# Selective scan on one core: states turned back by accumulating transposes, the gate on unturned sums, and a layer norm cut in two

**Profiler page.** One profiled execution on the slowest core, in us unless ns is written; L12 is line 12 of the kernel. 1 busy time (PEld: TensorE's weight loads), 2 busy tenths in 40 slices (PEclk: granted clock), 3 DMA queues, 4 the chain that ended last, 5 costly groups with the idle time before them and its releaser, 6 DMA issues.

```text
span 3731.2 us, 39445 instructions
## 1 busy us (share of the span) xinstructions
PE 3519.6 (94%) x11906; PEld 1917.9 (51%) x11906; DVE 3013.1 (81%) x4951; ACT 1753.0 (47%) x2744; POOL 641.6 (17%) x596
## 2 busy tenths in 40 slices
PE   8999999899999998899999999999999999999887
PEld 4666565544444444443444788655455455455343
DVE  8898988797979797889889876688388388388797
ACT  5877786632333322343443311255155155155297
POOL 2424242243433210133421100000000000000000
PEclk8999999999999999999999999999999999999998
DMA  4323241524342321433444410221021022021000
GB/s 152 120 80 136 69 147 60 197 88 147 98 155 93 135 90 60 176 139 112 149 149 146 158 43 23 103 70 60 21 73 66 21 70 70 20 70 64 31 12 34
DMA packets 91271, 345.83 MB, mean 93 GB/s; under 512 B 11841, under 2 KB 20161, under 8 KB 77793
## 3 DMA queue, kind: packets, MB, share of 16 engines
q1 hardware_dynamic: 61552, 226.90, 17.1%
q0 software_dynamic: 29552, 116.94, 9.3%
HBM read 280.88 MB, written 62.91 MB: 92 GB/s over the span
## 4 chain that ended last, share of the span: by engine, by line
PE 56%; DVE 22%; issue 11%; ACT 6%; DMA 3%; POOL 0%; DVEq 0%; ACTq 0%; POOLq 0%; SPq 0%
PE ps L1192 34%; PE ps L1580 6%; PE ps L1278 3%; PE ps L1411 3%; PE ps L1570 3%; DVE room L1745 2%; PE ps L1463 2%; DVE room L1749 2%; DMA room<-bc_scratch 2%; PE ps L1265 2%; DVE room L1753 1%; DVE stat L1709 1%; DMA kv_stash<-room 1%; DVE stat L2284 1%; DVE room L2280 1%
## 5 line engine op out<-in xcount | busy, mean ns | idle before, releaser
L1192 PE MATMUL ps<-lnT,room 128*128 128x512 f32 x2240 | 990.1, 598 | 22.8 <-DVE room L1967 14.7
L1192 PEld LDWEIGHTS ps<-lnT,room 128*128 128x128 f32 x2240 | 427.5, 192 | 569.2 <-issue 532.5
L1192 PE MATMUL ps<-room 128*128 128x512 f32 (+2 forms) x1824 | 675.8, 526 | 42.8 <-ACT room L1117 17.6
L675 POOL TENSOR_TENSOR idle<-idle 128x1 f32<-128x1 f32 x268 | 465.6, 1737 | 1265.5 <-ACT room L860 431.9
L1192 PEld LDWEIGHTS ps<-room 128*128 128x128 f32 (+1 forms) x1824 | 290.9, 164 | 405.4 <-issue 261.7
L1411 PE MATMUL ps<-room 128*128 128x512 f32 x864 | 377.9, 595 | 6.9 <-DVE room L1919 6.9
L787 ACT ACTIVATE room<-room,small 128x511 f32<-128x511 f32 x256 | 163.6, 710 | 367.8 <-DVE room L1749 367.7
L1815 DVE TENSOR_TENSOR_SCAN room<-room 128x2048 f32<-128x2048 f32 x64 | 283.1, 4424 | 19.6 <-ACT room L850 14.6
L1749 DVE TENSOR_TENSOR_SCAN room<-room 128x2048 f32<-128x2048 f32 x64 | 283.3, 4427 | 6.0 <-DVE room L1745 0.9
L1411 PEld LDWEIGHTS ps<-room 128*128 128x128 f32 x864 | 164.2, 191 | 213.0 <-issue 207.6
L1091 ACT ACTIVATE room<-ps,stat 128x512 f32<-128x512 f32 x256 | 199.0, 777 | 136.2 <-DVE stat L2226 136.2
(11 more groups left out here) (285 smaller groups left out, 5074.9 us busy)
## 6 DMA issues: line engine op xcount, KB each, us to landing
room<-in_ffn SPq DMA_DIRECT2D x16, 2048.0 KB, 10.5
room<-bc_scratch POOLq DMA_DIRECT2D x128, 256.0 KB, 3.6
room<-kv_stash SPq DMA_DIRECT2D x64, 512.0 KB, 3.3
kv_stash<-room POOLq DMA_DIRECT2D x96, 256.0 KB, 2.5
room<-stash POOLq DMA_DIRECT2D x24, 1024.0 KB, 5.3
room<-in_ffn SPq DMA_DIRECT2D x20, 1024.0 KB, 5.3
room<-in_ffn SPq DMA_DIRECT2D x24, 768.0 KB, 5.4
room<-in_ffn SPq DMA_DIRECT2D x12, 1536.0 KB, 8.2
```

The source lines that it names most:

```text
L675: nc.gpsimd.tensor_tensor(idle[:, :], idle[:, :], idle[:, :], ALU.add).then_inc(zeros_added, 1)
L1192: last = nc.tensor.matmul(out, lhsT, rhs, start=(i == 0), stop=(i == len(parts) - 1))
```

**Timings so far.**

- time, median of 3 runs: 3724.23 us (3723.33 to 3727.91)
- the profiled execution: 3732.76 us, span 3731.2 us
- TensorE busy: 3519.6 us (94%)
- VectorE busy: 3013.1 us (81%)
- ScalarE busy: 1753.0 us (47%)
- additions onto the sums, L1278: 512 instructions, 232.6 us busy
- turning of the states, L1265: 1024 instructions, 135.0 us busy
- start of the skip product (L1284) in batches 1 and 2: 233.89 and 407.93 us
- stage 2, first and last exponential (L1053): 1427.7 and 1505.4 us

**Reference program.**

```python
def _L0_xattn_ref(hidden_states, z, ...):            # 4 x 512 x 256 context; z = layernorm(x)
    u = silu(conv(in_proj_w @ hidden_states) + conv_b)     # batch, 512 channels e, 512 tokens l
    dt_lo, Bm, Cm = split(x_proj_w @ u)                    # 16 states n
    delta = softplus(dt_proj_w @ dt_lo + dt_proj_b)
    state = state * exp(delta * A[:, n]) + delta * u * Bm[n]   # scan over the tokens, for each n
    y = sum over n of state * Cm[n]
    y = (y + D * u) * silu(z)
...
x = x + tanh(g_xattn[0]) * _L0_xattn_ref(ctx, _layernorm(x), ...)
x = x + tanh(g_ffn[0]) * _L0_ffn_ref(_layernorm(x), ...)
x = x + tanh(g_xattn[1]) * _L1_xattn_ref(_layernorm(x), ctx, ...)   # softmax(q k) times the normed x
x = x + tanh(g_ffn[1]) * _L1_ffn_ref(_layernorm(x), ...)
```

**Modification.** In stage 0 the copies with the factor C are now turned back while they are added: per state 16 accumulating transposes of 128 x 128 onto sums that lie channels x tokens, where 4 products with the identity of 128 x 512 stood. The skip term D*u is therefore 4 products of 128 x 512 ahead of the first state, where 16 of 128 x 128 followed it. The silu of the normed x is taken unturned, in one instruction, by ScalarE. (With this the gate multiplies position by position of the [128, 2048] arrangement that both have.) The gated result y is then turned by TensorE, copied out by ScalarE and added to x. The second state of the next batch is scanned before that addition to x, and the first state is turned at the end of the batch before. In stage 2 the statistics and roots of the following norm are taken ahead of the row maxima, and the normed rows are written after the probabilities; the last batch of stage 2 norms the first batch of stage 3, which stage 3 did itself.

```diff
 def body(b, last):                                  # TensorE, stage 0
-    for t in range(NT):
-        pe.wait_ge(tile_taken, tile("h", n, t)[0] + 1)
-        mm = nc.tensor.matmul(ps[:, t, :], ident[:, :], hT3[:, t, :], start=(n == 0), stop=(n == DS - 1))
+    for t in range(NT):
+        taken = tile("h", n, t)[0] if n else b * len(BATCH_TILES) + (len(FIRST_TILES) - NT + t)
+        mm = add_h(t, taken, n == DS - 1)
...
+def add_h(t, taken, last):
+    pe.wait_ge(tile_taken, taken + 1)
+    for e in range(NE):
+        mm = nc.tensor.matmul(ps[:, e, t * P:(t + 1) * P], hT3[:, t, e * P:(e + 1) * P], ident[:, :],
+                              start=False, stop=last and t == NT - 1, is_transpose=True)
+    return mm
...
     if n == 0:
         pe.wait_ge(y_ready, b)
+        for e in range(NE):
+            mm = nc.tensor.matmul(ps[:, e, :], diag3[:, e, :], u3[:, e, :], start=True, stop=False)
+        mm.then_inc(Du_summed, 1)
...
-            for t in range(NT):
-                for e in range(NE):
-                    mm = nc.tensor.matmul(ps[:, t, e * P:(e + 1) * P], u3[:, e, t * P:(t + 1) * P],
-                                          diag3[:, e, :], start=False, stop=False)
-            mm.then_inc(Du_summed, 1)
...
-    if n == 10:
-        pe.wait_ge(ln_ready, b + (B * stage + 1))
-        for k in range(NT):
-            i, bank = tile("z", k)
-            free(i)
-            for t in range(NT):
-                mm = nc.tensor.transpose(ps[:, bank, t * P:(t + 1) * P], ln3[:, t, k * P:(k + 1) * P], ident[:, :])
-            mm.then_inc(tile_filled, 1)
...
+    pe.wait_ge(y_ready, b + 1)
+    turn(("y",), z3, tile)
+    if not last:
+        turn_h(DS, b * DS + (DS + 1), tile)
 # ScalarE, stage 0
-    for t in range(NT):
-        i, bank = tile("z", t)
-        act.wait_ge(tile_filled, i + 1)
-        nc.scalar.activation(zT3[:, t, :], ps[:, bank, :], ACT.Silu).then_inc(tile_taken, 1)
+    act.wait_ge(ln_ready, b + (B * stage + 1))
+    nc.scalar.activation(m_z, ln[:, :], ACT.Silu).then_inc(z_ready, 1)
...
+    take_y((front_b if last else front_a) + 1, last, tile)
 # VectorE, stage 0
     dve.wait_ge(nsum_done, b * DS + DS)
-    v.tensor_tensor(m_zT, ps[:, 0:4, :].rearrange("p a n -> p (a n)"), m_zT, ALU.mult).then_inc(y_ready, 1)
-    dve.wait_ge(y_ready, b + 1)
+    v.tensor_tensor(m_z, ps[:, 0:4, :].rearrange("p a n -> p (a n)"), m_z, ALU.mult).then_inc(y_ready, 1)
+    if not last:
+        state_of(b + 1, 1)
+    else:
+        ln_rows(stage + 1, 0)
+    dve.wait_ge(tile_taken, tile("y", NT - 1)[0] + 1)
 # VectorE, stage 2
 def softmax(b):
+    after = (stage, b + 1) if b + 1 < B else (stage + 1, 0)
+    ln_roots(after[1])
     for t in range(NT):
         dve.wait_ge(a_e, b * NT + (t + 1))
         v.tensor_reduce(neg[:, t:t + 1], ps[:, t, :], AX.X, ALU.max, negate=True).then_inc(a_max, 1)
-    if b + 1 < B:
-        layernorm(stage, b + 1)
     for t in range(NT):
         dve.wait_ge(a_exp, b * NT + (t + 1))
         link(v.reciprocal(inv[:, t:t + 1], total[:, t:t + 1]))
         v.tensor_scalar(P3[:, t, :], P3[:, t, :], inv[:, t:t + 1], None, ALU.mult).then_inc(a_P_ready, 1)
+    ln_rows(*after)
```

More of the change, by code:

```diff
@@ L56, in mamba_tiles @@
         early, late = kv_slots(n, last)
-        names += [("h", n, t) for t in range(4)]
+        if n:
+            names += [("h", n, t) for t in range(4)]
         if early is not None:
@@ L73, in mamba_tiles @@
             names += [("dt", 0, 2 * (n - 7) + e) for e in range(2)]
-        if n == 10:
-            names += [("z", t) for t in range(4)]
         if n == 15 and not last:
             names += [("c", 0), ("c", 1)]
+    names += [("y", t) for t in range(4)]
+    if not last:
+        names += [("h", DS, t) for t in range(4)]
     return {name: i for i, name in enumerate(names)}
@@ L83 @@
     + [("x", 0)] + [("dt", 0, e) for e in range(NE)] + [("c", 0), ("c", 1)]
-    + [("kv", i, half) for i in range(2, KV_LEAD) for half in range(2)])}
+    + [("kv", i, half) for i in range(2, KV_LEAD) for half in range(2)] + [("h", DS, t) for t in range(4)])}
 BATCH_TILES, LAST_TILES = mamba_tiles(False), mamba_tiles(True)
@@ L199, in const @@
             return small[:, a:a + n]
-        (m_h0, m_h1, m_delta, m_du, m_dA0, m_dA1, m_hT, m_zT, m_bcs, m_xd, m_cT, m_pad, m_diag, m_kctx, m_kv0, m_kv1) = split(
+        (m_h0, m_h1, m_delta, m_du, m_dA0, m_dA1, m_hT, m_z, m_bcs, m_xd, m_cT, m_pad, m_diag, m_kctx, m_kv0, m_kv1) = split(
             arena[:, :], *[NE * S] * 8, NBC * S, S, NT * XP, NE * (S + DC - 1), NE * P, CK * S, 4 * HD, 4 * HD)
@@ L212, in flamingo @@
         m_dA, m_h = (m_dA0, m_dA1), (m_h0, m_h1)
+        m_yT = {False: m_e, True: m_hT}
         m_bc = [m_bcs[:, i * S:(i + 1) * S] for i in range(NBC)]
-        hT3, zT3, cT3 = t3(m_hT, NT), t3(m_zT, NT), t3(m_cT, NT)
+        hT3, z3, cT3 = t3(m_hT, NT), t3(m_z, NE), t3(m_cT, NT)
         pad3 = t3(m_pad, NE)
@@ L302, in flamingo @@
         diag_ready = sem("diag_ready")
-        zeros_added = sem("zeros_added")
+        zeros_added, z_ready = sem("zeros_added"), sem("z_ready")
         Du_ready, stash_ready, stash_stored, Du_summed = sem("Du_ready"), sem("stash_ready"), sem("stash_stored"), sem("Du_summed")
@@ L505, in body @@
                             sp.wait_ge(Du_ready, b + 1)
-                            sp.dma_start(place, m_zT).then_inc(Du_stored, 16)
+                            sp.dma_start(place, m_z).then_inc(Du_stored, 16)
                         if n in (11, 13):
@@ L845, in ln_w, with take_h, take_y @@
                     nc.scalar.activation(m_w, m_w, ACT.Ln).then_inc(sp_ln, 1)
+                def take_h(n, tile):
+                    column = DR + DS + n % DS
+                    for t in range(NT):
+                        i, bank = tile("h", n, t)
+                        act.wait_ge(tile_filled, i + 1)
+                        nc.scalar.activation(hT3[:, t, :], ps[:, bank, :], ACT.Copy, scale=cT3[:, t, column:column + 1]
+                                             ).then_inc(tile_taken, 1)
+                def take_y(corrected, last, tile):
+                    act.wait_ge(sp_corrected, corrected)
+                    for t in range(NT):
+                        i, bank = tile("y", t)
+                        act.wait_ge(tile_filled, i + 1)
+                        nc.scalar.activation(t3(m_yT[last], NT)[:, t, :], ps[:, bank, :], ACT.Copy).then_inc(tile_taken, 1)
                 def decay(n):
@@ L870, in body @@
                             take_inproj(1, front_b, tile)
+                        if n == 4:
+                            act.wait_ge(x_done, b + B * stage)
                         if n in (4, 5):
@@ L876, in body @@
                             take_dt(0, n - 8, tile)
-                        for t in range(NT):
-                            i, bank = tile("h", n, t)
-                            act.wait_ge(tile_filled, i + 1)
-                            nc.scalar.activation(hT3[:, t, :], ps[:, bank, :], ACT.Copy,
-                                                 scale=cT3[:, t, DR + DS + n:DR + DS + n + 1]).then_inc(tile_taken, 1)
+                        if n:
+                            take_h(n, tile)
                         if n + 2 < DS and n != DS - 3:
@@ L909, in body @@
                         if n == 7:
-                            act.wait_ge(x_done, b + B * stage)
                             for e in range(NE):
-                                last_d = nc.scalar.activation(zT3[:, e, :], t3(m_u2, NE)[:, e, :], ACT.Copy,
+                                last_d = nc.scalar.activation(z3[:, e, :], t3(m_u2, NE)[:, e, :], ACT.Copy,
                                                               scale=const(("dd", 1))[:, e:e + 1])
@@ L920, in body @@
                             act.wait_ge(Du_stored, b * 16 + 16)
-                            for t in range(NT):
-                                i, bank = tile("z", t)
-                                act.wait_ge(tile_filled, i + 1)
-                                nc.scalar.activation(zT3[:, t, :], ps[:, bank, :], ACT.Silu).then_inc(tile_taken, 1)
+                            act.wait_ge(ln_ready, b + (B * stage + 1))
+                            nc.scalar.activation(m_z, ln[:, :], ACT.Silu).then_inc(z_ready, 1)
                     if not last:
                         take_c(tile)
+                    take_y((front_b if last else front_a) + 1, last, tile)
+                    if not last:
                         act.wait_ge(tile_taken, tile("c", 1)[0] + 1)
+                        take_h(DS, tile)
                 def load_exp():
@@ L950, in mamba @@
                 take_kv(3, 48, first_tiles)
+                take_h(DS, first_tiles)
                 act.wait_ge(b1_stored, 16)
@@ L1254, in dt, with turn, turn_h @@
                         product(ps[:, bank, :], [(wdt[m][:, e * P:(e + 1) * P], m_xd[0:DR, :])]).then_inc(tile_filled, 1)
+                def turn(place, a3, tile):
+                    for t in range(NT):
```

(56 more changed lines are left out.)

**Forecast.** The prediction took TensorE to bound a steady first-layer batch, VectorE after the change. 36 for the additions, less 2 for the turn of y, plus 11 for the attention gave 45 us off 3724, rounded to 43: 3681 us, between 3661 and 3703.

**After the run.** Run time stayed within half a per cent, down by 0.48%.

| | before | after |
|---|---|---|
| time, median of 6 runs | 3727.67 us (3723.33 to 3730.39) | 3709.65 us (3705.98 to 3718.49) |
| ratio | | 0.9952, 95% interval 0.9942 to 0.9961 |
| span of the profiled execution | 3731.2 us | 3707.1 us |
| TensorE busy, granted clock | 3519.6 us, 0.974 | 3437.8 us, 0.966 |
| end of stage 0 (end of its last addition to x) | 735.7 us | 726.7 us |

What follows compares the result with a forecast made beforehand.

Steps and rivals of the forecast that it cites:

- the second attention: Stage 2: roots ahead of the row maxima and rows behind shorten two VectorE waits by about 7 and 5 us; 11 us.
- the additions: Stage 0: 16 transposes per addition onto the sums; 10 us off each of three batches, 6 off the last, 36 us.
- the turn of y: Stage 0, batch edge: hidden behind the next batch's second state, except in the last batch, where it adds about 2 us.
- The pace of the accumulating transposes: Stage 0: 16 per addition take 1.75 us like the turning ones, 1.7 us less in each of 64 states.
- The strongest way to slower: Stage 0: accumulating transposes run at the pace of products, additions gain nothing; 3742 us, with chance 0.03 for slower.
- TensorE bounds a steady batch: Stage 0: TensorE, busy 165.5 of 174.0 us, is the limit; after falling to some 138, VectorE with 158 becomes it.
- the 10 us a batch: Stage 0: of at most 16 us a batch, 10 come off each of three, as part of VectorE's idle time stays.

**Why the prediction was wrong.**

The direction was right: faster, by 0.48%. The size was not: 18 us came of 43. It had said that TensorE bounds a batch of the first stage, that accumulating transposes would take 27 us off TensorE in each of them, of which 10 us would show, that turning the result y would cost 2 us in all, and that the second attention would give 11 us.

The sum was 36 us for the additions, less 2 for the turn of y, and 11 for the attention. Measured apart they are 23.0, 11.8 and 7.4 us: 13 us too much was booked for the additions, 10 too little for the turn of y, and 4 too much for the attention. The main cause is that TensorE's work didn't bound a batch. The batch follows a chain from engine to engine, in which ScalarE stops until stores of keys and values have landed: without that wait the changed kernel took 3689.87 us in place of 3709.65.

**The pace of the accumulating transposes was right.** An addition onto the sums went from 3.43 to 1.75 us where nothing holds it up, and to 2.39 us where it follows ScalarE's copies. TensorE's busy time in a batch fell only from 165.6 to 149.5 us, where some 138 were forecast. The additions fell from 57.9 to 34.0 us, but the turning of states and y rose from 34.5 to 41.5 us and one group of key and value products from 29.4 to 31.8, while the granted clock fell from 0.98 to 0.92. The forecast had no term for the clock. The strongest way to slower, transposes at the pace of products, did not come.

**The turn of y was mis-sized, the second largest loss.** The step that failed: "The turn of y lies behind the second state of the next batch, except in the last batch, where it adds about 2 us". That is 2 us in all, and it cost 11.8. With the transposes and copies of y left out, the changed kernel takes 3697.86 us in place of 3709.65, 11.8 us less, and the stage ends at 716.9 us in place of 726.7. The additions alone, on the kernel before, end it at 716.4. The turn can start only when the gate is done. TensorE has stood idle for 5.75 us by then, and it does the 32 transposes of y and of a state in 6.59 us. VectorE was indeed kept busy by a scan meanwhile, but the skip product and the projections of the next batch stand behind these transposes in TensorE's queue. Counted from the batch's first scan, the first of these projections starts after 18.3 us with the turn and 16.6 us without, and the decay of state 5 on ScalarE after 48.5 and 46.8 us. The scan of state 5 waits 2.72 us for it, and the step to it takes 9.43 us with the turn, 7.76 without it and 6.73 with the additions alone (9.19 in the kernel before). So each of the first three batches is 1.6 to 1.9 us longer, and by the last scan of the stage 7.2 us have come together. Behind the last batch nothing hides the turn, and from the last scan to the end of the stage it is 18.9 us in place of 16.3. These 2.6 us are what had been forecast as 2; what had been put at nothing is the 7.2.

**"TensorE bounds a steady batch" failed, and with it the 10 us a batch; this is the largest loss.** A share of 95% was read as a bound, and the 10 us as the part of VectorE's idle time that belongs to it. The additions alone took 19.3 us off the stage and 23.0 off the kernel, where 36 were expected: a batch with TensorE busy 147.7 us and VectorE 158.0 took 167.6. Nor was VectorE the limit: with 12 us a batch less of its convolutions the kernel before took 3735.3 us (3728.5 without that) and the changed kernel 3705.7 (3709.7). The batch is a chain that passes from engine to engine. VectorE's waits in it name ScalarE's decay, ScalarE's exponential and a broadcast row before and after the change alike; the row is asked for in a queue behind a store that waits for ScalarE. When this row was asked for earlier, its wait of 4.7 us went. A wait for ScalarE's exponential grew from 1.75 to 4.25 us, and TensorE paused for 2.81 us at the batch's start for a reason that the trace doesn't name, so that the profiled batch came to 173.1 us.

**What holds the batch then is in good part ScalarE's stream in order.** It is busy for 136.8 of 170.7 us, but it stops at each copy of keys and values until the store before it has landed, 41.8 us in the stage. With stores that read another buffer, and so without that wait, the changed kernel took 3689.87 us, 19.8 us less, and the batch 167.25 us, with the same instructions on every engine. Of this, 14.4 us came by the end of stage 0. ScalarE's idle time ahead of its copies of keys and values that ended with a store, in the changed kernel (us, times):

```profile
  DMA kv_stash<-room: 41.8, 21
```

The kernel before has 36.3 us of the same wait, and 33.4 us with the additions alone. So it stood there already when TensorE had the long additions; what its removal would give there was not run. The trace of the changed kernel shows why these stores are slow to start (timeline: GpSimd's small addition ahead of each store, VectorE's scan, ScalarE's copy):

```profile
368.14 4.42 DVE L1852 TENSOR_TENSOR_SCAN room<-room 128x2048 f32<-128x2048 f32 x1
368.39 4.16 POOL L680 TENSOR_TENSOR idle<-idle 128x1 f32<-128x1 f32 x1 [1.53 <-ACT room L881]
...
372.49 0.56 POOL L689 DMA_DIRECT2D kv_stash<-room  x1
...
376.65 0.60 ACT L881 ACTIVATE room<-ps 128x512 f32<-128x512 f32 x1 [1.68 <-DMA kv_stash<-room]
```

An addition of one element per partition lasts 4.16 us: it ends at 372.55, within 0.01 us of the scan. By this reading VectorE's instructions pace these stores, and a shorter TensorE doesn't move them; no run took the small additions away. The Trainium skill, "SBUF — State Buffer", section Terms, says that VectorE and GpSimd share a pair of ports, that it is locked for the whole instruction, and that the loser blocks fully. The trace agrees, by these two ends.

**The clock fell, and it cost at the batch's edge.** The granted clock of a batch went from 0.98 to 0.92. It shows in two places, near the end of that batch and at its edge (the columns are the stretch and its length, busy us of TensorE, its weight loads, VectorE, ScalarE and GpSimd, the granted clock, the DMA share and GB/s):

```profile
352.00:356.20 4.20, 3.77 (x17) 3.77 (x18) 4.08 (x3) 4.02 (x6) 0.00 (x0) 0.50 0.57 201
393.20:399.80 6.60, 6.56 (x33) 6.56 (x34) 6.48 (x2) 4.14 (x7) 0.00 (x0) 0.55 0.04 11
```

TensorE had waited 6.46 us ahead of the first and 5.75 us ahead of the second. The kernel before has such a place in its batch too, 0.50 from 359.5 to 363.2 us, behind a wait of 2.89 us. In the second stretch 32 transposes take 6.59 us where two sets at full clock take 3.50. Without the turn of y the 16 of the state alone take 3.65 us there, so the lower clock is no more than a part of what the turn costs. Nor does it alone hold the batch: the run without the waits for stores has 0.93 and is 3.5 us a batch shorter. The Trainium skill, "TensorE: Matmul & The Clock Gate", section What's actually happening, gives two levels, 1.2 and 2.4 GHz, of which TensorE's recent activity chooses one. The paces of 3.67 and 1.75 us for 16 transposes agree with such a factor.

**The second attention was over-forecast by a little.** Eleven microseconds were expected; alone, on the kernel before, the layer norm in two parts gave 7.4 (3.4 to 10.4). VectorE's waits for TensorE ahead of the row maxima did shrink, from 19.7 to 5.0 us, where 12 were forecast: the first division of the exponentials starts at 1423.2 us, where it was 1437.5, of which 7.2 us had been gained before the attention. In the trace the first product of the next stage came 20.5 us earlier with this part alone. What lies between 20.5 and 7.4 isn't settled: the profiled execution of the kernel before lies 5.1 us above the median of its runs and the other 6.3 below its own, and no other execution has a trace.

The parts add up: 23.0 us for the additions, 7.4 for the second attention, less 11.8 for the turn of y, is 18.6 us; 18.0 were measured for the whole change. Each part is a difference of medians that is known to some microseconds, so the close agreement is in part luck.

**What to carry to other kernels.**

A high busy share of one engine is not the bound; list what the other engines' waits name, and follow each one back to what it waited for in turn. Here VectorE's waits that name TensorE came to 1.04 us in a batch, the cheaper additions gave 6.4, the rest of it through waits that name ScalarE or a transfer, and 10 us were booked. When work is moved to the edge between two iterations, ask what stands behind it in the same engine's queue, not only whether another engine is busy meanwhile. Where one engine does many jobs in order, a wait in one of them, as for a store to land, delays all the others.

**What the runs showed of the hardware.**

- Float32 transposes of 128 x 128 that accumulate onto PSUM run at the pace of plain ones: 16 in 1.75 us. The same addition as four products of 128 x 512 with the identity took 3.43 us.
- A GpSimd addition on one element per partition took 4.16 us, to the end of a VectorE scan of 4.42 us that had begun 0.25 us before it.
- TensorE's granted clock was at its lower level (0.50, 0.55) right after idle stretches of 6.46 and 5.75 us in the changed kernel, and 0.50 after one of 2.89 us in the kernel before; 16 transposes then took 3.67 us in place of 1.75.
- 12 us less of VectorE a batch, in a batch in which it was busy 91 to 93% of the time, made the kernel before 6.8 us slower and the changed kernel 4.0 us faster, the latter within the spread of its runs.
